# Graph attention with residual and layer norm on eight cores: bias added by GpSimd, target copies on ScalarE, adjacency issued earlier

## What was changed

The bias is loaded once, spread over the partitions, into a new buffer `bias_bc` by SyncE's queue, and GpSimd adds it to `x_res` with one `tensor_tensor`; the accumulating transfer is gone. All four halves of the early target copies run on ScalarE, and the semaphore `dbc_vector` is gone, so that each wait is for a count of `dbc_scalar`. The rest of the first half of the adjacency is issued when x's piece 7 has landed instead of piece 9, the last. The number of zero products on TensorE is the same in both kernels.

```diff
@@ -71,6 +71,7 @@
     EARLY_UNITS = 4
     LEAD = 2
     ADJ_X = 3
+    ADJ_REST = 7
     ADJ_FIRST = 2
     ADJ_HALF = UNITS // 2
     WEIGHTS_AT = 10
...
@@ -260,6 +262,7 @@
             sp.dma_start(d_bc[:, HP:HEADS, :], d_spread.rearrange("(h b) p -> h (b p)", h=HEADS)[HP:HEADS, :]
                          .partition_broadcast(P)).then_inc(dbc_loaded, 16)
             sp.wait_ge(a_loaded[UNITS - 1], 16)
+            sp.dma_start(bias_bc[:, :], bias.partition_broadcast(P)).then_inc(bias_loaded, 16)
             sp.dma_start(x_res[:, :, :], x_own.rearrange("(b p) f -> p b f", p=P)).then_inc(res_loaded, 16)
             out_t = out.rearrange("(b p) f -> p b f", p=P)
             for e, (b0, nb) in enumerate(GROUPS[:-1]):
...
@@ -307,7 +310,7 @@
                 if c == OWN // PIECE - 1:
                     pe.wait_ge(dbc_scalar, 1)
                     spread_target(1, 0)
-                    pe.wait_ge(dbc_vector, 1)
+                    pe.wait_ge(dbc_scalar, 2)
                     spread_target(1, 1)
                 if c == TURN_AT:
                     pe.wait_ge(consts_ready, 1)
...
@@ -326,9 +329,7 @@
                 if i:
                     pe.wait_ge(sums_out, b + 1)
                 elif b == 2:
-                    pe.wait_ge(dbc_scalar, HP)
-                elif b == 3:
-                    pe.wait_ge(dbc_vector, HP)
+                    pe.wait_ge(dbc_scalar, 2 * HP)
                 elif b == HBANK:
                     pe.wait_ge(h_copied, CHUNKS)
                 nc.tensor.matmul(ps[:, b, 0:1], zeros16[:, :], zeros16[:, 0:1], start=True, stop=False, skip_group_check=True)
...
@@ -390,14 +391,14 @@
                 return nc.scalar.activation(mask8[:, k % NMASK, h, j, :], d_bc[:, i * HP + h, :],
                                             ACT.Sign, bias=s_all[:, at:at + 1], saturate=False)
 
-            def copy_target(h):
-                act.wait_ge(dbc_ready, 2 * h + 1)
-                nc.scalar.copy(d_bc[:, h, 0:PIECE], ps[:, 2, :]).then_inc(dbc_scalar, 1)
+            def copy_target(h, half):
+                act.wait_ge(dbc_ready, 2 * h + half + 1)
+                nc.scalar.copy(d_bc[:, h, half * PIECE:(half + 1) * PIECE], ps[:, 2 + half, :]).then_inc(dbc_scalar, 1)
 
             turn = 0
             for c in range(CHUNKS):
-                if c == 0:
-                    copy_target(0)
+                if c < OWN // PIECE:
+                    copy_target(0, c)
                 act.wait_ge(h_ready, c + 1)
                 b0 = HBANK + 2 * c % HBANKS
                 tiles = ps[:, b0:b0 + 2, 0:2 * DCOLS].rearrange("p b (t w) -> p b t w", t=2)
...
@@ -407,7 +408,8 @@
                 nc.scalar.copy(hp[:, :, CH * c * RW:CH * (c + 1) * RW].rearrange("p s (b t w) -> p b t s w", b=2, t=2),
                                tiles[:, :, :, 0:ROW].rearrange("p b t (s w) -> p b t s w", s=PASSES)).then_inc(h_copied, 1)
                 if c == OWN // PIECE - 1:
-                    copy_target(1)
+                    copy_target(1, 0)
+                    copy_target(1, 1)
                 if c == TURN_AT:
                     act.wait_ge(drows_ready, 1)
                     nc.scalar.copy(d_rows[:, :], ps[0:HEADS * BLKS, 0, 0:P]).then_inc(drows_copied, 1)
...
@@ -415,8 +417,7 @@
                     if at == c:
                         j, h = scalar_pairs(k)[turn % 2]
                         act.wait_ge(s_copied, (k * UT + j) // CH + 1)
-                        act.wait_ge(dbc_scalar, h + 1)
-                        act.wait_ge(dbc_vector, h + 1)
+                        act.wait_ge(dbc_scalar, 2 * (h + 1))
                         last = sign(k, j, h)
                         if turn % 2:
                             last.then_inc(signs_ready, 1)
...
@@ -547,10 +548,6 @@
                 at = slice((i * TILES + t0) * HP, (i * TILES + t1) * HP)
                 return nc.vector.tensor_scalar(neg_s[:, at], s_all[:, at], -1.0, None, ALU.mult)
 
-            def copy_target(h):
-                dve.wait_ge(dbc_ready, 2 * h + 2)
-                nc.vector.tensor_copy(d_bc[:, h, PIECE:OWN], ps[:, 3, :]).then_inc(dbc_vector, 1)
-
             loads = 0
             for c in range(CHUNKS):
                 while loads < len(XLOADS) and starts[loads] < min((c + X_AHEAD) * CH * P, N):
...
@@ -559,14 +556,10 @@
                                             op=ALU.max, apply_absolute_value=True).then_inc(reduced, 1)
                     loads += 1
 
-                if c == 1:
-                    copy_target(0)
                 dve.wait_ge(h_copied, c + 1)
                 if c == CHUNKS - 1:
                     largest_s(S_EARLY * CH, TILES, 1).then_inc(reduced, 1)
                 nc.vector.tensor_copy(s_tiles[:, :, c * CH:(c + 1) * CH, :], s_in_hp[:, :, c * CH:(c + 1) * CH, :]).then_inc(s_copied, 1)
-                if c == 1:
-                    copy_target(1)
                 if c == S_EARLY - 1:
                     largest_s(0, S_EARLY * CH, 0).then_inc(reduced, 1)
                 if c == NEGATED_EARLY:
...
@@ -576,8 +569,7 @@
                     if at == c:
                         dve.wait_ge(negated, 1)
                         j, h = vector_pairs(k)[pair]
-                        dve.wait_ge(dbc_scalar, h + 1)
-                        dve.wait_ge(dbc_vector, h + 1)
+                        dve.wait_ge(dbc_scalar, 2 * (h + 1))
                         last = compare(k, [(j, h)])
                         if pair == len(vector_pairs(k)) - 1:
                             last.then_inc(compared, 1)
...
@@ -685,7 +677,7 @@
                     dve.wait_ge(first_end, 5)
                     last = nc.vector.tensor_tensor(first, total[:, :, :, 0:FO], rden[:, :, :].unsqueeze(3).to_broadcast([P, BLKS, HP, FO]), ALU.mult)
                 else:
-                    dve.wait_ge(res_biased, 16)
+                    dve.wait_ge(res_biased, 1)
                     dve.wait_ge(first_end, 6)
                     last = nc.vector.tensor_tensor(y[:, :, 0:HP * FO], y[:, :, 0:HP * FO], x_res[:, :, 0:HP * FO], ALU.add)
                 last.then_inc(first_end, 1)
...
@@ -829,7 +821,7 @@
             pool.wait_ge(x_loaded[ADJ_X], 16)
             for u in range(ADJ_FIRST):
                 load(u)
-            pool.wait_ge(x_loaded[len(XLOADS) - 1], 16)
+            pool.wait_ge(x_loaded[ADJ_REST], 16)
             for u in range(ADJ_FIRST, ADJ_HALF):
                 load(u)
             pool.wait_ge(s_copied, CHUNKS)
...
@@ -847,9 +839,10 @@
                 pool.dma_start(vals[:, n % NV, 0, :, :].rearrange("p t w -> p (t w)"),
                                fbuf[:, n % NF, :, :, :].rearrange("p q k v -> p (q k v)")).then_inc(hi_cast, 16)
                 if n == RES_CAST:
+                    pool.wait_ge(bias_loaded, 16)
                     pool.wait_ge(res_loaded, 16)
-                    pool.dma_start(x_res[:, :, :], bias.partition_broadcast(P).unsqueeze(1).to_broadcast([P, BLKS, FEAT]),
-                                   accum_op=ALU.add).then_inc(res_biased, 16)
+                    nc.gpsimd.tensor_tensor(x_res[:, :, :], x_res[:, :, :], bias_bc[:, :].unsqueeze(1).to_broadcast([P, BLKS, FEAT]),
+                                            ALU.add).then_inc(res_biased, 1)
 
             pool.wait_ge(half_ready, 1)
             for e, (b0, nb) in enumerate(GROUPS):
```

More of the change, by code:

```diff
@@ L138, in gat_residual_layernorm @@
         e12 = sb("e12", [P, SC, 2], F32)
+        bias_bc = sb("bias_bc", [P, FEAT], F32)
         d_col = sb("d_col", [P, HEADS, BLKS], F32)
@@ L169, in gat_residual_layernorm @@
         res_loaded = sem("res_loaded")
+        bias_loaded = sem("bias_loaded")
         x_loaded = [sem(f"x_loaded{i}") for i in range(len(XLOADS))]
@@ L187, in gat_residual_layernorm @@
         dbc_scalar = sem("dbc_scalar")
-        dbc_vector = sem("dbc_vector")
         h_ready = sem("h_ready")
```

## The program it belongs to

```python
def gat(x, adj_matrix, weight, att_src, att_dst, bias):
    h_prime = (x @ weight.T).reshape(n, heads, f_out)
    alpha_src = jnp.sum(h_prime * att_src, axis=-1)
    alpha_dst = jnp.sum(h_prime * att_dst, axis=-1)
    C = alpha_src[None, :, :] + alpha_dst[:, None, :]
    adj_t = adj_matrix.T[..., None]
    tau = adj_t * jnp.exp(jnp.maximum(0.2 * C, C))
    tau_sum = jnp.sum(tau, axis=1, keepdims=True)
    z = jnp.einsum('mnh,nhf->mhf', adj_t * (tau / tau_sum), h_prime)
    return z.reshape(n, heads * f_out) + bias

x = layernorm(x + gat(x, adj, ...), axis=-1)
```

## Baseline

| what | before |
|---|---|
| time, median of 3 runs | 265.16 us (264.86 to 265.62) |
| time of the profiled execution | 263.55 us |
| its span, slowest core (core 1) | 261.7 us; the cores 248.5 to 261.7 us |
| TensorE busy | 230.2 us (88%) |
| VectorE busy | 208.3 us (80%) |
| ScalarE busy | 204.9 us (78%) |
| GpSimd busy | 28.7 us (11%) |
| DMA queue of casting and accumulating transfers | 47.5% of 16 engines' span |
| bias transfer into x_res, issue to landing, core 1 | 29.5 us |
| the same, core 7 | 16.7 us |
| cast of values, issue to landing, median of 7 | 3.0 us |

### One profiled run, no edit

The page is one execution under the profiler, slowest core; times in us unless marked ns, Lnnn a source line. Parts: engine busy times, 40 slices in busy tenths (PEclk is TensorE's granted clock), DMA queues, the critical chain, the costliest instruction groups (busy, mean ns, idle before and its releaser), DMA issues.

```text
span 261.7 us, 7368 instructions; the slowest of 8 cores (248.5 to 261.7 us)
## 1 busy us (share of the span) xinstructions
PE 230.2 (88%) x3294; PEld 225.1 (86%) x3294; DVE 208.3 (80%) x312; ACT 204.9 (78%) x228; POOL 28.7 (11%) x57
## 2 busy tenths in 40 slices
PE   8699939999999999999999997009999999999970
PEld 7388839999999999999999997009999999999970
DVE  3539979999999698969999499719698988950793
ACT  2329948799999989997997899953999999960241
POOL 2200898000000000000000300000000000000121
PEclk9968866888888888888888888657999999999997
DMA  6997499999999999999750214460202021000011
GB/s 117 289 230 110 34 61 80 88 82 90 83 193 95 83 89 86 85 89 85 71 124 0 49 19 19 19 62 3 44 4 44 3 45 37 6 3 3 3 43 40
DMA packets 10752, 17.72 MB, mean 68 GB/s; under 512 B 1088, under 2 KB 4320, under 8 KB 10592
## 3 DMA queue, kind: packets, MB, share of 16 engines
q0 software_dynamic: 6656, 10.81, 47.5%
q1 hardware_dynamic: 3776, 6.24, 8.7%
q10 hardware_dynamic: 288, 0.20, 0.2%
HBM read 39.98 MB, written 0.54 MB: 155 GB/s over the span
## 4 chain that ended last, share of the span: by engine, by line
PE 79%; issue 8%; DVE 4%; ACT 4%; DMA 3%; SPq 0%; POOLq 0%; POOL 0%
PE ps L356 50%; PE ps L352 25%; DMA x_all<-in_xT 3%; PE ps L304 3%; ACT mask L390 2%; ACT hp L407 1%; DVE x_top L558 1%; PE ps L289 1%; DVE fbuf L618 0%; SPq L255 0%; POOLq L98 0%; POOL rstd L857 0%; DVE d_bc L552 0%; DVE neg_s L548 0%; DVE hp L736 0%
## 5 line engine op out<-in xcount | busy, mean ns | idle before, releaser
L356 PE MATMUL ps<-vals,mask 128*128 128x132 f16 x2048 | 200.0, 233 | 14.7 <-issue 14.7
L356 PEld LDWEIGHTS ps<-vals,mask 128*128 128x128 fp8e4 x2048 | 172.3, 103 | 14.9 <-issue 14.9
L390 ACT ACTIVATE mask<-d_bc,s_all 128x1024 fp8e4<-128x1024 f32 x166 | 175.0, 1139 | 7.1 <-PE ps L356 7.1
L352 PE MATMUL ps<-vals,adj_low 128*128 128x132 f16 x512 | 102.0, 236 | 0.0
L352 PE MATMUL ps<-vals,x_all 128*128 128x132 f16 x512 | 97.0, 230 | 0.0
L531 DVE TENSOR_SCALAR mask<-d_bc,neg_s 128x1024 fp8e4<-128x1024 f32 x90 | 65.8, 752 | 5.4 <-PE ps L356 5.3
L352 PEld LDWEIGHTS ps<-vals,adj_low 128*128 128x128 fp8e4 x512 | 54.0, 105 | 0.1
L352 PEld LDWEIGHTS ps<-vals,x_all 128*128 128x128 fp8e4 x512 | 51.9, 101 | 0.0
L542 DVE SCALAR_TENSOR_TENSOR mask<-mask,x_all 128x1024 int32<-128x1024 int32 x32 | 39.0, 1222 | 8.9 <-DMA x_all<-in_adj 7.0
L542 DVE SCALAR_TENSOR_TENSOR mask<-mask,adj_low 128x1024 int32<-128x1024 int32 x32 | 39.2, 1226 | 3.8 <-ACT mask L390 3.8
L847 POOL DMA_DIRECT2D vals<-fbuf x7 | 4.2, 596 | 170.4 <-DVE fbuf L648 102.5
(11 more groups left out here) (89 smaller groups left out, 78.3 us busy)
## 6 DMA issues: line engine op xcount, KB each, us to landing
adj_low<-in_adj POOLq DMA_DIRECT2D x16, 256.0 KB, 23.2
x_all<-in_adj POOLq DMA_DIRECT2D x16, 256.0 KB, 68.5
x_all<-in_xT SPq DMA_DIRECT2D x6, 512.0 KB, 10.8
vals<-fbuf POOLq DMA_DIRECT2D x7, 264.0 KB, 3.0
x_all<-in_xT SPq DMA_DIRECT2D x4, 256.0 KB, 12.2
d_bc<-d_spread SPq DMA_DIRECT2D x1, 1024.0 KB, 12.5
x_res<-in_x_own SPq DMA_DIRECT2D x1, 512.0 KB, 3.9
x_res<-in_bias POOLq DMA_DIRECT2D x1, 512.0 KB, 29.5
```

The source lines that it names most:

```text
L352: nc.tensor.matmul(ps[:, b, HP * 2 * PW:SETS * 2 * PW].rearrange("p (l h v) -> p l h v", l=2, h=HP), adj_unit(u)[:, j, m], v.rearrange("p ...
L356: last = nc.tensor.matmul(ps[:, b, h * 2 * PW:(h + 1) * 2 * PW].rearrange("p (l w) -> p l w", l=2), mask8[:, k % NMASK, h, j, m], v[:, :, ...
L390: return nc.scalar.activation(mask8[:, k % NMASK, h, j, :], d_bc[:, i * HP + h, :], ACT.Sign, bias=s_all[:, at:at + 1], saturate=False)
```

## Expected

Not arithmetic but TensorE's 14.7 us standstill and VectorE's 7.2 us wait for the bias transfer bound the kernel. Bias 13.2 + head 2 = 15.2 us; 265.16 - 15.2 = 250.0 us, range 246.5 to 253.5.

## On the chip

New time over old: 0.931, so faster.

| | before | after |
|---|---|---|
| time, median | 265.01 us (264.26 to 265.62, 4 executions) | 247.39 us (245.1 to 248.8, 4 executions) |
| ratio, 95% interval | 1 | 0.931 (0.919 to 0.943) |
| spans of the cores, profiled execution | 248.5 to 261.7 us | 240.6 to 247.1 us |
| TensorE's one long issue wait | 14.3 to 19.1 us on six cores, 4.0 and 0.7 us on two | none |

The changed kernel is 17.6 us faster; the forecast was 15.2. In another session six more executions had a median of 244.86 us beside 262.36 us of the kernel before, ratio 0.9334 (0.9282 to 0.9386). The first interval is wide mainly because in some executions one or two pairs of cores are granted a TensorE clock of 0.81 over most of the run: with such a pair the changed kernel took 248.8 us twice, without one 245.1 and 246.0 us.

A forecast was written before the change was run, and what follows sets the result against it.

The forecast's parts named there:

- The transfer as the cause of TensorE's wait: Core 1 from 162.2 us: TensorE's 14.7 us standstill read as its instructions queued behind the accumulating bias transfer.
- The many small pieces as the reason: Bias transfer issued at 145.9 us, landing 29.5 us later: TensorE's next instructions queue behind its many small pieces.
- The size by comparing the slowest core with the one that had hardly stalled (13.2 us): Without the bias transfer, cores should come out like core 7: span 248.5 us instead of core 1's 261.7, 13.2 us saved.
- GpSimd's addition at 1 to 3 us off the path: One GpSimd addition of 128 x 1024 numbers, with a small load, replaces the bias transfer: estimated 1 to 3 us.
- The head, 2 us kept of 3.6: Head: with ScalarE doing the target copy, products begin near 11.5 us instead of 15.14; 2 of 3.6 us kept.
- a burden on x: Head: the last x load lands at 27.3 us, possibly later with adjacency in front of it; no separate size given.

## Looking back

### Why the forecast was right, and what it missed

The changed kernel took 247.39 us, the forecast was 250.0 us with a range of 246.5 to 253.5.

**Main cause.** The broadcast accumulating transfer of the bias kept TensorE's instructions from arriving, and its removal gave 13.7 us: the bias part of the change alone took the kernel from 263.45 to 249.73 us, and an unread transfer of the same kind added to the changed kernel took it back to 263.97 us, ratio 1.002 to the kernel before. In the kernel before, core 1's TensorE stood still for 14.7 us though masks were ready, and no packet of the instruction queue landed from 145 to 173 us. Two things settle that it waited for instructions: it stopped in the middle of a unit, where the program has no wait, and on all 24 cores of the three kernels that have such a transfer it stopped at one of two products, 256 instructions apart. Their longest gap between instruction packets was 15.6 to 31.9 us; without the transfer it was at most 9.5 us. The Trainium skill ("Runtime: NRT & Kernel Launch", "Instruction fetch mechanics") says that an engine's instructions come in 16 KiB blocks of 256 over a DMA queue of its own, at a cost that is mostly hidden. The trace agrees on the blocks (26 packets, 0.43 MB on that queue, stops 256 apart); hidden the cost was not, with 14 to 19 us on six of eight cores. How the DMA engines take turns between the two queues no run shows.

**The transfer as the cause of TensorE's wait, not VectorE's wait for the residual: right.** With the unread transfer VectorE had its residual at 166.85 us without waiting, and TensorE still waited 16.2 us; that core ended 16.1 us later.

**The many small pieces as the reason: not borne out.** The same 512 KB as a plain write, in pieces of 4 KB instead of 512 B, also brought the wait back (3.8 to 19.7 us on the eight cores), and the kernel took 257.69 us instead of 244.86. The forecast did not depend on this reason, since either way the transfer goes.

**The size by comparing the slowest core with the one that had hardly stalled (13.2 us): right, 13.7 measured.** The comparison was a fair one: both cores were at the lower clock, began the main stage at 38.6 and 38.8 us and closed pass 1 at 139.0 and 139.3 us, and differed in the wait (14.7 and 0.7 us). On core 1 VectorE lost 7.2 us to its own wait for the biased residual while TensorE stood still, and the rest of the loss shows behind it, as TensorE has to catch up.

**GpSimd's addition at 1 to 3 us off the path: right.** It took 2.37 us and ended 20 us before its reader.

**The head, 2 us kept of 3.6: right in size, but only for cores at the lower clock.** The forecast did not tell the cores apart by their clock. Spans of all executions, sorted by the clock of the core, show where the copies pay (the changed kernel was measured in other sessions than the other three):

| median span, us (cores) | lower clock | full clock |
|---|---|---|
| bias part alone | 247.05 (24) | 244.1 (8) |
| bias part, ScalarE's copies | 245.1 (14) | 244.85 (18) |
| bias part, early adjacency | 247.5 (26) | 241.35 (22) |
| all three (the changed kernel) | 246.0 (6) | 241.5 (74) |

The copies are worth 2.0 and 1.5 us at the lower clock, and nothing at full clock; why nothing there, no run shows. As cores at the lower clock set the time, the kernel with the bias part and the copies took 247.67 us, 2.06 us less than with the bias part alone. With both changes of the head TensorE waits for x's last piece (0.4 to 3.5 us on all eight cores of one profile, up to 3.1 on seven of another; without the early adjacency 0.4 us on one core). What that costs is not settled: the main stage began at 36.85 us in the median of the first profile and at 35.7 in the second, against 35.5 without the early adjacency.

**What the sum left out: the early adjacency's gain in pass 1.** The forecast took it only as a burden on x, and it read pass 1 from two cores at the lower clock, where TensorE is the limit. There pass 1 lasts 100.4 us with the adjacency late or early. On cores at full clock VectorE had waited 7.3 to 10.8 us for adjacency; now it is issued at 20.15 instead of about 27 us, these waits are 2.2 to 6.9 us, and on core 3 pass 1 went from 100.2 to 91.9 us. By the table the early adjacency is worth 2.8 and 3.4 us at full clock, and costs 0.5 and 0.9 us at the lower clock. So the time gains from it only when no pair of cores is at the lower clock: then the changed kernel took 244.3 to 246.5 us, and the one execution with late adjacency and no such pair 247.06 us (in another session, so about 2 us, not measured side by side).

**Luck.** That 247.39 us lies inside the range hangs on the clocks. It is the median of two executions with a pair at the lower clock (248.8 us) and two without (245.1 and 246.0), and the latter lie below the range's lower end of 246.5 us. Counted as a gain, the forecast does better: 15.2 us forecast, 17.6 and in the second session 17.5 measured, where the sum had left out what the adjacency gives at full clock.

### What to carry to other kernels

When TensorE waits for "issue" while its inputs are ready, look whether it stopped where the program has a wait, and whether all cores stopped behind the same instruction; then count the packets of the instruction queue in that stretch, and look for a long transfer in flight. Here it did not help that nobody read what was transferred; only taking the transfer away did. Spread a small vector over the partitions once with a small load and let an idle engine repeat it, instead of having a transfer read the same 512 B a thousand times: here 2.4 us of an idle engine in place of a transfer of 16.7 to 29.5 us. And read a stage on cores of both clocks before leaving a change out of the sum, as one change can pay on the one kind and not on the other; here the copies and the early adjacency each did.

### What the runs showed of the hardware

- TensorE's issue waits of 0.7 to 19.7 us begin behind its 2,000th or 2,128th product, 256 instructions apart with the weight loads, on all 24 cores of the three kernels with the slow transfer, between 150 and 162 us; up to 31.9 us pass between two packets of the instruction queue.
- A 512 KB transfer that repeats one row of 512 B took 16.7 to 30.1 us on GpSimd's queue, plain or accumulating; 512 KB of distinct rows took 3.9 to 7.0 us on SyncE's, and 264 KB from SBUF 3.0 us on GpSimd's.
- Pairs of cores run pass 1 at a granted clock of 0.81 (between the two levels, 1.2 GHz or 0.50 and 2.4 GHz or 1.00), from the head's dense products on (core 0 after: 0.84 in 10 to 12 us, 0.81 from 12 us) until 170 us, where it rises to 1.00 while TensorE stays fully busy. At the end of the head it dips to 0.50 (32 to 42 us), after TensorE was busy for 1.4 of the 4 us from 28 us on. The Trainium skill ("TensorE: Matmul & The Clock Gate", "Seeing it yourself") tells of a limiter at 13/16 for a whole die. The 13/16 agrees with 0.81; the extent does not, as cores 0 and 1 had it while cores 2 and 3 of the same die had 0.97 and 1.00 from 100 to 165 us, and in a second session no core of the changed kernel had it in six executions.
- In the long wait of the kernel with the unread accumulating transfer (core 0) the clock fell from 0.81 to 0.50 (1.2 GHz) once TensorE was idle, and it stood at 0.50 when the products began again.
